# Reordering the start of the key/value pass, the gates of the attention tiles and the W1 loads

## The diff under test

The kernel's work stays the same; instructions change places, and some waits name other semaphores.

- Start: SyncE issues Wk's first piece behind x's first subtile, ahead of the other three. TensorE transposes subtile n just ahead of key group n, n under 4. VectorE and ScalarE normalise and cast in that order. ScalarE gets one early activation with Ln.
- Products of keys and values: `kk(0..3)` stand behind groups 21 to 24 and not all behind 23, `kk(4..6)` behind 26, 28 and 30, each one group later in relation to its values, and `kk(7)` inside tile 2.
- Attention part: `shift3` goes ahead of `scaled`; four fold pieces of tiles 4 to 7 go ahead of the gates, and only one behind every second residual; gate 7 goes ahead of `sums2(t+1, 3)`; the last `attn` stands behind u group 7; the scaled rows of tile 2 stand behind its u phase; the fourth transpose of a tile is issued behind the load of `ln1`.
- Loads: W1's blocks 0, 1 and 2 wait for the o groups of tile 0, 1 and 2 (before: for the first `scaled`, block 2 for the last `kk`); block 4 waits for the last xh transpose (`d_x2` at 512), where W2's block 6 waited for it.

```diff
@@ -301,9 +301,9 @@
 
 
         e.wait_ge(d_id, 16)
-        for u in range(4):
-            turned(0, u)
         for n, (t, u, i) in enumerate(FIRST):
+            if n < 4:
+                turned(0, n)
             if i == 0:
                 e.wait_ge(a_tr, 8 * t + 2 * u + 2)
             if n >= 4:
@@ -311,15 +311,14 @@
                 k0 = FIRST[n - 4][2] < 2
                 e.wait_ge(v_k if k0 else v_v, sum((g[2] < 2) == k0 for g in FIRST[:n - 3]))
             kv_group(t, u, i, 2 + n % 4)
-            if n == 7:
+            if n == 6:
                 turned(1, 0)
             if t == 1 and i == 0 and u < 3:
                 turned(1, u + 1)
-            if n == 23:
-                for U in range(4):
-                    kk(U)
-            if t == 1 and i == 3:
-                kk(4 + u)
+            if n in (21, 22, 23, 24):
+                kk(n - 21)
+            if n in (26, 28, 30):
+                kk(n // 2 - 9)
         for t in range(2, NT):
             e.wait_ge(d_tr[t % 2], 64 * (t // 2))
             for u in range(4):
@@ -332,7 +331,7 @@
                     else:
                         e.wait_ge(v_v, 2 * U - 3 + i)
                     kv_group(t, u, i, 2 + i)
-                    if i == 1 and U > 8:
+                    if i == 1:
                         kk(U - 1)
         kk(31)
 
@@ -371,8 +370,8 @@
             for c in range(8):
                 b = turn("u", t, c)
                 proj(b, wu_sb, ln1[t % 2], c).then_inc(p_u, 1)
-                if t < 7 and c in (0, 1, 4, 6):
-                    attn(t + 1, (0, 1, 4, 6).index(c))
+                if t < 7 and c in (0, 1, 4, 7):
+                    attn(t + 1, (0, 1, 4, 7).index(c))
             for g in range(8):
                 b = turn("o", t, g)
                 u, hf = g // 2, g % 2
@@ -440,26 +439,28 @@
                    stage[i % 2][:, 0:2048]).then_inc(a_cw, 1)
 
         e.wait_ge(v_init, 1)
+
+        e.activation(rst[:, 3:4], epst[:], AF.Ln)
         rstd1(0)
+        cast_w(0)
+        turned(0, 0)
         for n in range(1, 4):
             rstd1(n)
-            turned(0, n - 1)
-        turned(0, 3)
-        cast_w(0)
+            turned(0, n)
         cast_w(1)
         rstd1(4)
+        turned(1, 0)
         rstd1(5)
-        turned(1, 0)
+        turned(1, 1)
+        rstd1(6)
         relu_k(0)
+        turned(1, 2)
+        rstd1(7)
         relu_k(1)
-        rstd1(6)
-        turned(1, 1)
+        turned(1, 3)
         relu_k(2)
         relu_k(3)
-        rstd1(7)
-        turned(1, 2)
         cast_w(2)
-        turned(1, 3)
         relu_k(4)
         relu_k(5)
         cast_w(3)
@@ -578,41 +579,39 @@
             if t:
                 rstd3(t - 1)
             for j in range(8):
-                if t == 0 and j == 0:
-                    for u in (2, 3):
-                        rstd2(0, u)
-                        norm2(0, u)
                 if t < 7:
                     evict_q(t + 1, j)
                 else:
                     evict_h(0, j)
+                if t == 0 and j in (1, 3):
+                    rstd2(0, 2 + j // 2)
+                if t == 0 and j in (2, 4):
+                    norm2(0, 1 + j // 2)
                 if t and 1 <= j <= 4:
                     norm3(t - 1, j - 1)
...
@@ -684,11 +683,11 @@
         e.memset(epst[:], 1e-5).then_inc(v_init, 1)
         e.memset(kvbd[:], 0.0).then_inc(v_init, 1)
         sums1(0, 0)
+        norm1(0, 0)
+        cast_w(0)
         for u in range(1, 4):
             sums1(0, u)
-            norm1(0, u - 1)
-        norm1(0, 3)
-        cast_w(0)
+            norm1(0, u)
         e.wait_ge(d_bk, 16)
 
         def first(n):
...
@@ -847,19 +846,23 @@
             shift2(0, u)
         for u in (2, 3):
             sums2(0, u)
+        for u in (2, 3):
             shift2(0, u)
         for t in range(NT):
             if t == 0:
                 e.wait_ge(d_bo, 16)
                 for u in range(4):
                     add_bo(0, u)
+            if t:
+                shift3(t - 1)
             for c in range(7):
                 scaled(t, c)
-                if t and c == 2:
-                    shift3(t - 1)
             if t:
                 for u in range(4):
                     add_bo(t, u)
+            if t >= 4:
+                for k in range(4, 8):
+                    fold_piece(t - 4, k)
             more = t < 7
             gate(t, 0)
             if more:
@@ -880,10 +883,9 @@
             if more:
                 shift2(t + 1, 2)
             gate(t, 6)
+            gate(t, 7)
             if more:
                 sums2(t + 1, 3)
-            gate(t, 7)
-            if more:
                 shift2(t + 1, 3)
             if t == 3:
                 e.wait_ge(d_l3[0], 16)
@@ -891,8 +893,10 @@
                               chunks(l3c[0])[:, :, 2:17:2]).then_inc(v_odd, 1)
             for g in range(8):
                 residual(t, g)
-                if t >= 3:
-                    fold_piece(t - 3, g)
+                if t == 7:
+                    fold_piece(4, g)
+                elif t >= 3 and g % 2:
+                    fold_piece(t - 3, g // 2)
         for b in range(5, 8):
             for k in range(8):
                 fold_piece(b, k)
@@ -927,11 +931,12 @@
 
 
     def sp(e):
-        for u in range(4):
-            e.dma_start(out=sub(xa[0], u),
-                        in_=x_d[0][u * 128:(u + 1) * 128, :]).then_inc(d_xp[0][u], 16)
-            if u == 0:
-                e.dma_start(out=ident[:], in_=cb_d).then_inc(d_id, 16)
+        def load_x(t, u):
+            e.dma_start(out=sub(xa[t], u),
+                        in_=x_d[t][u * 128:(u + 1) * 128, :]).then_inc(d_xp[t][u], 16)
+
+        load_x(0, 0)
+        e.dma_start(out=ident[:], in_=cb_d).then_inc(d_id, 16)
 
         def load_w(i):
             for h in (0, 1):
@@ -939,11 +944,12 @@
                             in_=wkv_d[i][:, h * 2048:(h + 1) * 2048]).then_inc(d_st[i % 2][h], 16)
 
         load_w(0)
+        for u in (1, 2, 3):
+            load_x(0, u)
         e.dma_start(out=bc_sb[:, 0:1024], in_=bc_d[:, 0:1024]).then_inc(d_bk, 16)
         load_w(1)
         for u in range(4):
-            e.dma_start(out=sub(xa[1], u),
-                        in_=x_d[1][u * 128:(u + 1) * 128, :]).then_inc(d_xp[1][u], 16)
+            load_x(1, u)
         e.wait_ge(a_cw, 1)
         e.wait_ge(v_cw, 1)
         load_w(2)
@@ -972,22 +978,24 @@
         e.wait_ge(d_ls[1], 64)
         e.dma_start(out=chunks(ln1[1]), in_=ln1_d[1], transpose=True).then_inc(d_l1[1], 16)
         e.dma_start(out=rows_sb(xr[1]), in_=rows(x_d[1])).then_inc(d_xr[1], 16)
-        def turn2(t):
-            for u in range(4):
+        def turn2(t, us):
+            for u in us:
                 e.wait_ge(a_xh, 4 * t + u + 1)
                 if u == 0 and t:
                     e.wait_ge(v_z2, 8 * t)
                 e.dma_start(out=chunks(xh)[:, :, u * 128:(u + 1) * 128],
                             in_=sub(xh_tm, u), transpose=True).then_inc(d_x2, 16)
 
-        turn2(0)
+        turn2(0, range(4))
         for t in range(NT):
             if t < 7:
-                turn2(t + 1)
+                turn2(t + 1, (0, 1, 2))
             if t + 2 < NT:
                 e.wait_ge(p_u, 8 * t + 8)
                 e.dma_start(out=chunks(ln1[t % 2]), in_=ln1_d[t + 2],
                             transpose=True).then_inc(d_l1[t % 2], 16)
+            if t < 7:
+                turn2(t + 1, (3,))
             if t == 1:
                 e.wait_ge(d_l3s[0], 16)
                 for dst, lo, s in ((e1_sb, 1, d_e1), (e2_raw, 9, d_e2)):
@@ -1041,15 +1049,15 @@
         e.wait_ge(p_kv, 65)
         e.dma_start(out=wo_sb[:], in_=wo_d).then_inc(d_w["wo"], 16)
 
-        e.wait_ge(v_z2, 1)
         e.wait_ge(d_w["wo"], 16)
         for b in range(3):
-            if b == 2:
-                e.wait_ge(p_kk, 32)
+            e.wait_ge(p_o, 8 * b + 8)
             e.dma_start(out=w1_sb[b][:], in_=w1_d[b]).then_inc(d_w1[b], 16)
             e.wait_ge(d_w1[b], 16)
         e.wait_ge(p_q, 64)
         for b in (3, 4):
+            if b == 4:
+                e.wait_ge(d_x2, 512)
             e.dma_start(out=w1_sb[b][:], in_=w1_d[b]).then_inc(d_w1[b], 16)
             e.wait_ge(d_w1[b], 16)
         e.wait_ge(p_u, 56)
@@ -1065,7 +1073,6 @@
         for b in (5, 6, 7):
             e.dma_start(out=w1_sb[b][:], in_=w1_d[b]).then_inc(d_w1[b], 16)
             e.wait_ge(d_w1[b], 16)
-        e.wait_ge(d_x2, 512)
         e.dma_start(out=w2_sb[6][:], in_=w2_d[6]).then_inc(d_w2[6], 16)
         e.wait_ge(p_o, 64)
         for b in (1, 2, 3):
```

More of the change, by code:

```diff
@@ L588, in act @@
                     evict_h(0, j)
+                if t == 0 and j in (1, 3):
+                    rstd2(0, 2 + j // 2)
+                if t == 0 and j in (2, 4):
+                    norm2(0, 1 + j // 2)
                 if t and 1 <= j <= 4:
                     norm3(t - 1, j - 1)
[L591 to L594, removed]
             if t == 7:
```

(29 more changed lines are left out.)

## The program it belongs to

```python
# attention, with n = layernorm(x), 16 heads of 64 columns
q = relu(heads(n @ Wq + bq)); k = relu(heads(n @ Wk + bk)); v = heads(n @ Wv + bv)
u = n @ Wu + bu
kv = abs_clamp(einsum('bhnd,bhne->bhde', k, v))        # over all 4096 rows
out = layernorm(einsum('bhnd,bhde->bhne', q, kv)) * ln_w + ln_b
x = x + (u * out) @ Wo + bo
# FFN, with z = layernorm(x); m1, m2 are products of the first rows of z,
# so W1 and W2 gain a term each that depends on the data
h = gelu(z @ (W1 + scale * m1).T + b1)                 # 4096 hidden columns
x = x + h @ (W2 + scale * m2).T + b2
```

## Baseline

| what | before |
|---|---|
| time, median of 3 runs | 1545.54 us (1543.72 to 1548.91) |
| the profiled execution | time 1548.57 us, span 1546.7 us |
| spans of the 8 cores in it | 1533.7 to 1546.7 us |
| TensorE busy | 1484.8 us (96%) |
| TensorE busy in 0 to 800 us, of 800 | 741.5 us |
| VectorE busy, ScalarE busy | 587.7 us, 428.1 us |
| DMA | 169.10 MB, 109 GB/s on average |
| granted TensorE clock, mean | 0.996 |

### Profiler output for the unedited kernel

The page is one execution under the profiler, slowest core; times in us unless marked ns, Lnnn a source line. Parts: engine busy times, 40 slices in busy tenths (PEclk is TensorE's granted clock), DMA queues, the critical chain, the costliest instruction groups (busy, mean ns, idle before and its releaser), DMA issues.

```text
span 1546.7 us, 19639 instructions; the slowest of 8 cores (1533.7 to 1546.7 us)
## 1 busy us (share of the span) xinstructions
PE 1484.8 (96%) x7232; PEld 685.1 (44%) x7232; DVE 587.7 (38%) x1010; ACT 428.1 (28%) x660; POOL 10.4 (1%) x23
## 2 busy tenths in 40 slices
PE   5889999889999999899999999999999999999999
PEld 2444444344444444344444444444444444444444
DVE  5655674476668877579610010100100100100101
ACT  3411221435744435441041040130130230320320
POOL 0000000000000000000000000000000000000000
PEclk9999999999999999999999999999999999999999
DMA  9689926485975659899221201202201211201101
GB/s 300 217 178 191 225 75 137 109 170 157 211 201 125 172 137 183 184 190 216 62 80 48 84 5 55 82 0 57 80 13 49 76 29 40 68 8 41 62 14 41
DMA packets 165740, 169.10 MB, mean 109 GB/s; under 512 B 127888, under 2 KB 127888, under 8 KB 162192
## 3 DMA queue, kind: packets, MB, share of 16 engines
q1 hardware_dynamic: 154464, 119.62, 29.6%
q0 software_dynamic: 2736, 23.07, 9.4%
q10 hardware_dynamic: 8448, 25.17, 4.5%
HBM read 109.12 MB, written 50.33 MB: 103 GB/s over the span
## 4 chain that ended last, share of the span: by engine, by line
PE 75%; DVE 8%; issue 5%; DMA 5%; ACT 4%; SPq 2%; ACTq 0%; DVEq 0%; POOLq 0%
PE psum L298 29%; PE psum L290 25%; PE psum L253 12%; PE psum L227 6%; DMA w<-w1t 2%; PE psum L382 2%; DVE bn L769 2%; SPq L980 1%; DVE bn L630 1%; ACT ub L519 1%; DVE w L908 1%; DMA xh<-xh_tm 1%; DVE w L840 1%; PE psum L262 1%; ACT q_sb L492 1%
## 5 line engine op out<-in xcount | busy, mean ns | idle before, releaser
L290 PE MATMUL psum<-l3c,w 128*128 128x512 bf16 x2048 | 446.7, 381 | 6.6 <-ACT h_sb L556 6.6
L298 PE MATMUL psum<-w,h_sb 128*128 128x512 bf16 x2048 | 443.3, 379 | 1.2 <-DVE w L908 1.2
L556 ACT ACTIVATE h_sb<-psum,cf 128x512 bf16<-128x512 f32 x256 | 175.3, 687 | 652.1 <-PE psum L290 650.8
L290 PEld LDWEIGHTS psum<-l3c,w 128*128 128x128 bf16 x2048 | 200.9, 98 | 250.9 <-issue 11.4
L298 PEld LDWEIGHTS psum<-w,h_sb 128*128 128x128 bf16 x2048 | 200.3, 98 | 243.1 <-issue 1.7
L926 DVE TENSOR_TENSOR outc<-psum,x_sb 128x512 f32<-128x512 f32 x64 | 43.9, 691 | 644.0 <-PE psum L298 643.5
L382 PE MATMUL psum<-wo_sb,prod 128*128 128x512 bf16 x512 | 115.1, 383 | 11.8 <-DVE prod L803 11.8
L253 PE MATMUL psum<-wk_sb,ln 128*128 128x512 bf16 x512 | 117.4, 384 | 6.5 <-ACT wk_sb L439 2.7
L227 PE MATMUL psum<-ln,wq_sb 128*128 128x512 bf16 x512 | 112.5, 379 | 6.5 <-ACT q_sb L492 3.3
L227 PE MATMUL psum<-ln,wu_sb 128*128 128x512 bf16 x512 | 116.4, 379 | 0.0
L253 PE MATMUL psum<-wv_sb,ln 128*128 128x512 bf16 x512 | 116.2, 381 | 0.0
(11 more groups left out here) (66 smaller groups left out, 671.4 us busy)
## 6 DMA issues: line engine op xcount, KB each, us to landing
x_sb<-x_d SPq DMA_DIRECT2D x8, 2048.0 KB, 9.0
out<-outc SPq DMA_DIRECT2D x64, 256.0 KB, 2.0
xr<-x SPq DMA_DIRECT2D x7, 2048.0 KB, 14.4
stage<-wkv SPq DMA_DIRECT2D x8, 1024.0 KB, 15.7
ln_d<-ln_tm SPq DMA_DIRECT2D x8, 1024.0 KB, 16.5
x_sb<-x SPq DMA_DIRECT2D x4, 2048.0 KB, 11.9
w<-w1t POOLq DMA_DIRECT2D x8, 1024.0 KB, 11.2
x_d<-xr ACTq DMA_DIRECT2D x4, 2048.0 KB, 7.6
```

The source lines that it names most:

```text
L290: mm = e.matmul(b, w[:, k * 512 + (jc % 4) * 128:k * 512 + (jc % 4 + 1) * 128], ch(l3c[t % 2], k), start=(k == 0), stop=(k == 7), skip_gro ...
L298: return e.matmul(bank(b), h_sb[:, jc * T + u * 128:jc * T + (u + 1) * 128], w2_sb[jc // 4][:, (jc % 4) * D + hf * 512:(jc % 4) * D + (hf ...
L556: e.activation(h_sb[:, jc * T:(jc + 1) * T], bank(bank_of[("h", t, jc)]), AF.Gelu, bias=b1s[:, jc:jc + 1]).then_inc(a_h, 1)
```

## Timing with the edit

Change in run time: -1.0%.

The kernel after is faster: its time is 0.990 of the time before, with a 95% interval of 0.9878 to 0.9923. The seven executions of it that were compared took 1529.06 to 1540.13 us, with a median of 1531.86 us. Of 1545.54 us before, 1% is 15.5 us. (Left out on both sides are executions in which one die ran at a lower clock, and those over 1.5% above the fastest of the same kernel.) A second series of the same kernel gave 0.9889 (0.9852 to 0.9927), so the gain is settled at about 1%.

What follows compares the result with a forecast made beforehand. The prediction took the kernel as bound by TensorE, 96% busy, with its idle time and lost clock to win. Terms of 27 us won less 5 us given back took 1545.5 us to 1523.5 us, between 1512 and 1536.

Steps and rivals of the forecast that it cites:

- the give-back: W1/W2 loads and W2's fold: block 4's later load pushes later blocks, and W2's late-started fold reaches TensorE; 5 us lost.
- Start of the kernel: First 20 us: Wk's piece moved ahead of three x subtiles comes some 5 us earlier; 4 us won.
- Products of keys and values one group later: Keys times values: values are there one group later even while VectorE lags; 6 us of waits and 2 us of clock.
- Gates ahead of statistics and folds: Attention, o groups' 11.8 us wait for the gates: 6 us of it and 2 us of clock won.
- `shift3` ahead of the scaling: Tile 7, FFN groups waiting 6.6 us for ScalarE: `shift3` first wins 5 us of wait and 2 us of clock.
- The rival, that late loads make the kernel slower by idling TensorE, at 1552 us: W1's and W2's late loads some 25 us late, W2's fold late, TensorE idle, clock down; chance of slower 0.04.

## Review

### Why the prediction was right in its direction and wrong on `shift3` and on the give-back

The forecast was 1523.5 us, 22 us less than before, as 27 us won less 5 us given back. Measured was 0.990 of before, 15.5 us less. The main cause of the measured outcome: TensorE reached the last attention tile 22.6 us earlier (o group 0 of tile 7 at 627.86 us, not 650.44, on one core followed in both traces), and then waited 8.7 us for W1's last block and ran four groups at a lower clock, so that 12.5 us reached the end on that core. On cores whose block came in time the full gain stayed: two of them ended at 1513.5 and 1513.9 us, where the cores took 1533.7 us at the least before. The time is that of the slowest core, and the slowest core before had a stall that the followed one did not have, which is likely why the kernel won more than 12.5 us.

- **Start of the kernel, priced at 4 us: measured 2.6 us.** The first matmuls of keys came at 13 to 15 us and not at 20 to 21 us, but then each of the first groups waited for its own piece of x, 6.4 us in four waits, and the clock granted between 20 and 40 us was 0.91 on that core. The DMA engines were already 88% busy in the first 20 us before, so it is likely, though not tested, that what one piece won the others lost.
- **Products of keys and values one group later, priced at 8 us: measured 8.6 us.** The wait for fresh v fell from 7.6 to 1.8 us and the clock between 60 and 80 us rose from 0.91 to 1.00. Of the 11 us of lead at tile 2, 3.6 us were lost again before the attention part; waits for DMA transposes of tiles 2 to 7 rose there from 0.6 to 3.4 us. This loss was not in the sum.
- **Gates ahead of statistics and folds, priced at 8 us: measured 15 us in the attention part on the followed core.** 4.9 us fell in tile 0, where ScalarE had held q's evictions behind two normalisations: a wait of 3.3 us with a clock of 0.91, both gone after. That was in the diff and not in the sum. It is apart from the release of the W1 loads: with these released as before, this stretch took the same 47.6 us as in the kernel after, where before it took 51.0 to 52.7 us. 10.2 us came over tiles 1 to 7, 1.5 us a tile; the o groups' wait for the gates fell from 11.8 to 6.8 us in all.
- **`shift3` ahead of the scaling, priced at 7 us: wrong.** This is one step that failed. The wait of 5.0 us it was to remove stood on core 4 alone in the trace before. The other seven cores waited 1.6 to 1.8 us for ScalarE there, and 1.1 us after, so the step was worth 0.5 to 0.7 us. The price was read from the slowest core's rows as if it were the kernel's. What made core 4 stall was late xh transposes (VectorE waited 7.8 us for them), which moving `shift3` doesn't hasten: the wait only passes to the next work that needs them. With W1's block 4 free again to load beside the transposes, three cores stalled in that place although `shift3` stood first, for 31.9, 13.6 and 32.8 us. What the change did against this stall is the wait of block 4: with it the last four transposes took 13.5 to 14.1 us to issue on all cores, and not 15.6 to 27.9 us.
- **The give-back, priced at 5 us: measured 10.0 us on the followed core, and at another place.** This is the other step that failed. It said that block 4's later load pushes the blocks behind it, and that the fold of W2 would then reach TensorE, because it takes VectorE 61 us where TensorE needs 55 us. The fold of W2 did not: TensorE waited 1.2 us for it before and after on the followed core, and the fold took 50.8 to 56.7 us on the cores of both traces. The 61 us were a misreading, 128 times 478 ns, where the pieces overlap and the same row says 50.8 us busy. What reached TensorE was the fold of W1's last block: 8.7 us of wait where 0.8 us had been, and 2.1 us of lower clock in the four groups after (9.19 against 7.07 us). The push of the queue was real but small, 2.1 us; the last three W1 loads took 49.7 us and not 43.9 us, and no term stood for that; what lengthened them stays open. The rows read for the estimate were core 4's, whose stall had given the queue some 6 us of slack; four other cores had under 1 us or none. With one W2 block moved behind W1's last blocks the wait was gone on all eight cores of the traced execution; with block 4 freed it was gone on the five cores that did not stall.
- **The rival, that late loads make the kernel slower by idling TensorE, at 1552 us:** TensorE did idle behind a late load with the clock down, but at the fold of W1 and not at that of W2, which the rival named, and at 10 us and not 25.
- **What the sum lacked altogether** is the release of W1's blocks 0 to 2 by the o groups. With these three blocks released as before and all else as changed, the gain was gone: 0.9989 of before, with a wait of 20.0 us for one transpose on one core. The change issues that transpose ahead of another one and so earlier, and the later release keeps the loads away from it. The Trainium skill, in "Trainium Kernel Development and Optimization", section "Key Constraints", says that transfers issued from SyncE's, ScalarE's and GpSimd's queues run on the same 16 engines and interleave. The traces agree: one transpose took 4.73 us to issue with no W1 load beside it and 17.52 us with one.

That the time came out as near as it did is partly luck: `shift3` was priced some 6 us too high and the attention part 7 us too low, and the two cancel.

What stays open: what lengthened the last three W1 loads on some cores; what `shift3` is worth alone, which was read from traces and not run; whether either way of shortening the queue makes the kernel faster (block 4 freed: 1524.9, 1528.3 and 1561.1 us; one W2 block moved back: 1522.7, 1539.9 and 1546.7 us); and how often a transpose stalls.

### What to carry to other kernels

Speeding up one stage moves the deadline of every load that the next stage needs, but not the loads that stand in a queue; compute for each core how long after a common mark the last load lands and how long TensorE needs to get there, and the slack (here 0 to 7 us) is the most that the change may use up. Read a wait on all cores before pricing it: a stall that one core of eight shows is an event, and the time of the kernel, being that of the slowest core, often is its price. Where a transpose by DMA feeds TensorE, decide which bulk loads may run beside it, and look again whenever the transpose or the loads move: here a transpose issued one place earlier in its queue met a load that it had missed before, and leaving three loads where they were cost 1%, as much as the whole change won. Before multiplying a mean duration by a count, look at the busy time in the same row: 128 pieces of 478 ns were busy for 50.8 us and not 61 us.

### What the runs showed of the hardware

- Transposes by DMA and bulk loads slow each other. Issuing the last four xh transposes took 13.5 to 14.1 us on eight cores where block 4 of W1 waited for them; where it did not, 14.7 to 46.8 us, and block 4 itself took 8.6 to 31.7 us to land. For the transpose of `ln1` for tile 2 it was 4.1 to 6.7 us in the kernel after, and 10.6 to 19.9 us beside the third W1 load, with W1's blocks released as before. The DMA engines' busy share was 0.79 to 1.07 from 295 to 355 us on the core with the 17.52 us transpose, while they moved 101 to 155 GB/s; between 20 and 40 us, with plain loads, they moved 312 to 345 GB/s at a share of 0.99 to 1.00.
- The same program differs between cores by up to 15 us (1513.5 to 1528.3 us) at mean granted clocks of 0.996 to 0.999. The same three loads of 1 MB took 41 us together on one core, which moved 7.5 MB in all meanwhile, and 50 us on another, which moved 10.0 MB; what set the order of the traffic was not found.
- The granted clock fell to a mean of 0.75 over 20 us that had one idle stretch of 8.7 us, and to 0.54 over 20 us where TensorE was busy for 4.91 us; at 2.4 GHz as full speed, both mean that part of the stretch was at 1.2 GHz.
